# Audio tower on one core: low parts of batch 0 directly behind its normalisation, and new written-out orders of work on four engines

## The chip, the cores and the metric

One core of a Trainium2 chip runs the whole kernel in one launch. The metric is the time of one execution on the device in microseconds; before the change the median of three is 401.07 us. The engines run in parallel, each through its own queue of instructions, and wait for each other through semaphores: TensorE (PE, with its weight loads as PEld), VectorE (DVE), ScalarE (ACT), GpSimd (POOL) and SyncE (SP), whose queue issues most DMA transfers.

## The reference

Input x is 16 batches x 4 channels x 375 positions. Three parts follow one another.

1. Nine blocks of a dilated convolution with 3 taps, each `x = x + bn(relu(conv(x)))`, then a projection from 4 to 64 channels: a tensor of 16 x 375 x 64.
2. Attention on the layer norm of that: `h = h + attn(layernorm(h))`. The attention normalises again, computes q, k and v for 8 heads of 32, a gate `sigmoid(x @ W_gate.T + b_gate)`, a softmax over 375 x 375 scores per head, applies the gate and projects back to 64.
3. A layer with eight experts: `h = h + ffn(layernorm(h))`. Eight gates per token, `sigmoid(logit) > 0.5`, choose which expert matrices are added; the sum's signs (64 x 64 per token) are multiplied with the signs of the token, and the result is scaled. There are 256 possible gate patterns, so the kernel holds a table with the signs for each pattern.

## The kernel before

**Prologue (to about 35 us).** The nine convolution blocks run for all batches at once, and on TensorE the table of signs is computed between them. The projection to 64 channels is written in three parts (`PARTS`, L331): batches 0 to 2, 3 to 8, and 9 to 15. The result, already centred, is `cen`.

**Roots of the layer norms.** The reciprocal deviations are a power of -0.5 on GpSimd: `deviations` (L1074) computes `stat[2:4]` from arguments that VectorE writes in `deviation_args` (L891: one row sum over the squares and two small operations). Batch 0 and batches 1 to 2 are done first; the others are done in groups of `LATE` (L332): 3 to 5, 6 to 10, 11 to 15. Their squares are computed on GpSimd (`square_late`, L1085). `normalise` (L363) is seven operations per batch: it writes the normalised values in two fp16 parts, `zsp`. Their first four multiply, the rest add or subtract. VectorE does batches 0, 1 and 2, GpSimd the later ones (`next1` to `next4` in its list).

**The steps.** A software pipeline of 19 steps (s = -2 to 16 and two more) works on several batches at once. In step s, stage T transposes batch s+2 (`tokT`), stage P projects batch s+1 (q0, q1, k0, k1, gate0, gate1, v0, v1, v2), stage A does the attention of batch s, F ends batch s-1 (`final`, its norm, gate logits, gathers from the table), X does batch s-2 (six products, six reductions) and Y writes batch s-3. So step -2 holds T alone, step -1 T and P, step 0 T, P and A, step 1 also F, step 2 also X, and step 3 everything. Steps 16 and on use short lists (`TENSOR_TAIL` and so on).

**The order of work** is written out by hand: `TENSOR`, `SCALAR`, `VECTOR` and `GPSIMD` (L57 to L72) name the pieces in the order in which each engine does them within a step. Each step has 24 scores (8 heads x 3 tiles of 125 queries), numbered 0 to 23: TensorE writes score k into one of five banks, VectorE takes its row maximum (`max`, L1021), ScalarE its exponential (`exp`, L790), which frees the bank. TensorE is two scores ahead of its own list (`AHEAD`), so the last two entries `score` of a step are scores 0 and 1 of the next batch. Four scores form a group g. VectorE inverts its sums (`inverse`), GpSimd scales v by them (`values`, L1107), TensorE multiplies with the probabilities (`attend`, L618). The first `inverse`, `values` and `attend` of a list belong to group 5 of the batch before. `gate_old` and `gate_new` apply the gate to each half of the heads.

**q and k.** TensorE computes a projection into one of two `work` banks, ScalarE copies it as fp16 (`high`, L724), VectorE writes what is missing as a second fp16 (`low`, L935), which frees the bank. Four DMAs of SP for q and four for k (`stack_rows`, L345) then bring high and low parts of each head under each other in `stack`; a batch's scores wait for all eight (L655). The two `work` banks alternate, and each use waits for the use before it in its bank to be freed; class `Banks` works that out from the lists.

**The table** is combined on VectorE behind maxima 4, 6, 8 and 10 of step 0 (`table_part`, L1023), stored to memory, and read back by indirect DMAs of GpSimd (`gather0` to `gather2`).

Step -1 goes through the same four lists as every step, and does those pieces of them whose stages are on. In the prologue's end before the change, VectorE normalises batches 0 and 1 and computes the arguments of the first late group ahead of its steps (L914 to L918); behind the list of step -1 follow the arguments of the second group, the normalisation of batch 2, and the arguments of the third (L1043 to L1050). GpSimd does all three late powers ahead of its steps (L1092 to L1097).

## Time and profile before

| | us |
|---|---|
| median of the three runs (400.8 to 406.07) | 401.07 |
| the profiled execution, of which all rows here are | 401.14 |
| its span, first to last instruction | 399.3 |
| mean granted clock of TensorE, share of full | 0.989 |
| PE busy, share of the span | 364.9, 91% |
| DVE busy | 352.5, 88% |
| ACT busy | 330.6, 83% |
| POOL busy | 263.3, 66% |

The shares are means over stages with different limits. The kernel has a start without attention, a first step of attention, a long run of equal steps and an end; the rows further down are cut by these stages. Busy time of an engine counts an instruction from start to end, and neighbours overlap by some hundredths of a microsecond up to 0.1 us.

### The profile page before, as it was taken

To read this page: it belongs to the slowest core of one execution; us is meant where nothing else is said; L and a number is where in the kernel's file an instruction comes from. 1 tells how busy PE (TensorE), PEld (TensorE's weight loads), DVE (VectorE), ACT (ScalarE), POOL (GpSimd) and SP (SyncE) were. 2 spreads that over 40 slices of the span, in tenths; PEclk is the share of its full clock that TensorE was granted. 3 is DMA by queue.
4 is the path that set the end of the run, shared out by engine and by line. 5 is a ranking of instruction groups with operands and counts; after the bars stand their busy time and mean duration, and the time that the engine had idled before them with its cause. 6 is when DMAs were issued, how large, how long until landed. Compare 5 with 4: busy or idle time off the path is not lost.

```text
span 399.3 us, 9466 instructions
## 1 busy us (share of the span) xinstructions
PE 364.9 (91%) x3136; PEld 214.8 (54%) x3136; DVE 352.5 (88%) x871; ACT 330.6 (83%) x1046; POOL 263.3 (66%) x428
## 2 busy tenths in 40 slices
PE   8998658989999999999999999999999999998795
PEld 3444324444656565656565656565656565645364
DVE  5679797979999999999999999999999999999443
ACT  2655377999999999999999999999999999987210
POOL 5546794466686868686868686868686464657550
PEclk9999898999999999999999999999999999999999
DMA  7200424235454635354535453545354535341331
GB/s 147 33 1 0 156 78 182 79 106 208 137 186 135 191 134 191 134 170 152 189 135 185 139 184 139 181 137 185 139 183 139 184 139 183 135 137 59 112 130 48
DMA packets 29868, 54.73 MB, mean 137 GB/s; under 512 B 4362, under 2 KB 23130, under 8 KB 29819
## 3 DMA queue, kind: packets, MB, share of 16 engines
q1 hardware_dynamic: 22826, 28.90, 21.5%
q0 software_dynamic: 6912, 25.17, 19.2%
q8 instruction: 25, 0.41, 0.4%
q14 instruction: 25, 0.20, 0.1%
q10 hardware_dynamic: 80, 0.05, 0.0%
HBM read 26.95 MB, written 2.58 MB: 74 GB/s over the span
## 4 chain that ended last, share of the span: by engine, by line
PE 42%; DVE 27%; ACT 20%; POOL 5%; issue 4%; DMA 1%; SPq 1%; POOLq 0%; DVEq 0%; ACTq 0%
DVE mx L1021 16%; ACT probs L790 14%; PE attend L618 6%; PE scores L636 6%; PE work L566 5%; PE work L596 5%; ACT qk L724 5%; DVE entry L961 4%; POOL stat L1078 3%; PE scores L459 2%; PE work L554 2%; PE work L453 2%; PE work L585 2%; PE work L545 2%; PE scores L482 2%
## 5 line engine op out<-in xcount | busy, mean ns | idle before, releaser
L790 ACT ACTIVATE probs<-scores,mx 125x375 f32<-125x375 f32 x384 | 218.7, 587 | 6.6 <-DVE mx L1021 6.4
L1021 DVE TENSOR_REDUCE mx<-scores 125x1 f32<-125x375 f32 x384 | 189.9, 533 | 1.8 <-PE scores L636 1.6
L636 PE MATMUL scores<-stack 128*125 128x375 f16 x384 | 114.3, 340 | 9.4 <-ACT probs L790 8.8
L790 ACT ACTIVATION_READ_ACCUMULATOR probs<-scores,mx 125x1 f32 x384 | 84.6, 220 | 0.0
L1134 POOL DMA_INDIRECT entry<-sign_table,idx x48 | 48.3, 1006 | 51.8 <-DVE idx L970 32.4
L636 PEld LDWEIGHTS scores<-stack 128*125 128x125 f16 x384 | 49.5, 136 | 59.1 <-ACT probs L790 50.4
L618 PE MATMUL attend<-probs,vn 125*32 125x375 f32 x768 | 77.7, 491 | 3.5 <-POOL vn L1107 3.3
L1107 POOL TENSOR_TENSOR vn<-vv,ri 125x128 f32<-125x128 f32 x96 | 46.8, 493 | 46.1 <-DVE ri L1007 39.3
L961 DVE TENSOR_TENSOR entry<-entry,sgn 125x1024 f16<-125x1024 f16 x96 | 69.5, 730 | 5.3 <-DMA entry<-sign_table,idx 5.3
L596 PE MATMUL work<-ident,entry 125*128 125x125 f16 x720 | 52.3, 218 | 2.1 <-DVE entry L961 1.7
L596 PEld LDWEIGHTS work<-ident,entry 125*128 125x128 f16 x720 | 45.0, 98 | 11.4 <-DVE entry L961 7.5
L545 PE MATMUL work<-znT,wh 128*128 128x375 f16 x96 | 31.6, 330 | 5.4 <-DVE qk L935 5.1
L935 DVE SCALAR_TENSOR_TENSOR qk<-work,qk 128x375 f16<-128x375 f32 x64 | 33.9, 532 | 2.6 <-ACT qk L724 2.5
L724 ACT ACTIVATE qk<-work 128x375 f16<-128x375 f32 x64 | 31.2, 488 | 5.4 <-PE work L548 5.4
L546 PE MATMUL work<-znT,wl 128*128 128x375 f16 x96 | 31.4, 327 | 0.0
L618 PEld LDWEIGHTS attend<-probs,vn 125*32 125x32 f32 x768 | 16.8, 108 | 26.9 <-issue 18.6
L732 ACT ACTIVATE gate<-work,gbh 128x375 f32<-128x375 f32 x32 | 19.1, 595 | 6.2 <-PE work L546 5.4
L566 PE MATMUL work<-wfh,att 128*125 128x65 f32 x192 | 23.1, 270 | 0.0
L1078 POOL TENSOR_TENSOR stat<-stat,half 125x30 f32<-125x30 f32 (+3 forms) x5 | 17.1, 3430 | 8.4 <-DVE stat L896 8.4
L566 PEld LDWEIGHTS work<-wfh,att 128*125 128x125 f32 x192 | 22.2, 189 | 0.0
L545 PEld LDWEIGHTS work<-znT,wh 128*128 128x128 f16 x96 | 11.2, 117 | 18.5 <-issue 10.0
L739 ACT ACTIVATE vv<-work 125x256 f32<-125x256 f32 x48 | 18.8, 393 | 2.5 <-PE work L556 0.8
(156 smaller groups left out, 601.9 us busy)
## 6 DMA issues: line engine op xcount, KB each, us to landing
stack<-qk SPq DMA_DIRECT2D x128, 187.5 KB, 2.3
out<-yo SPq DMA_DIRECT2D x16, 93.8 KB
sign_table<-table SPq DMA_DIRECT2D x1, 1024.0 KB, 4.2
entry<-sign_table,idx POOLq DMA_INDIRECT x48, 5.3
w<-in_w_in SPq DMA_DIRECT2D x2, 256.0 KB, 6.6
cw<-in_conv_w SPq DMA_DIRECT2D x1, 384.0 KB, 4.4
ow<-in_out_w SPq DMA_DIRECT2D x1, 260.0 KB
bits<-in_c_bits SPq DMA_DIRECT2D x1, 128.0 KB
```

The lines of the kernel that those rows point to most:

```text
L545: pe.matmul(o[:, 0:N], wh[:, col:col + 128], znT[:, src, :], start=True, stop=False)
L566: mm = pe.matmul(o[0:TP, (C + 1) * t:(C + 1) * (t + 1)], att[:, g, TP * t:TP * t + TP], wfh[:, g, :], start=False, stop=(g == HG - 1), ski ...
L596: mm = pe.matmul(pack(s, t, ring), entry[0:TP, t, 128 * k:128 * k + 128], ident[0:TP, 0:TP], start=(k == 0), stop=(k == 15), skip_group_ch ...
L618: mm = pe.matmul(attend[32 * h:32 * h + 32, 0:N], vn[:, g % SLOTS, h, :], probs[:, g % SLOTS, h, :], start=(g % TT == 0), stop=(g % TT == ...
L636: pe.matmul(scores[0:TP, (24 * b + k) % SB, 0:N], slots[:, 0, i, hg, TP * t:TP * t + TP], slots[:, 1, i, hg, :], start=True, stop=True).th ...
L724: act.activation(qk[:, 2 * (i // 2), i % 2, :], work[:, ring.bank(name), 0:N], ACT.Copy, scale=(-SCALE if i < 2 else 1.0)).then_inc(high_r ...
L790: act.activation(probs[:, g % SLOTS, i, :], scores[0:TP, (24 * s + k) % SB, 0:N], ACT.Exp, scale=-1.0, bias=mx[:, g % SLOTS, i:i + 1], acc ...
L935: dve.scalar_tensor_tensor(qk[:, 2 * (i // 2) + 1, i % 2, :], work[:, ring.bank(name), 0:N], (-SCALE if i < 2 else 1.0), qk[:, 2 * (i // 2 ...
L961: dve.tensor_tensor(e, e, signs.unsqueeze(2).to_broadcast([TP, C // 2 // LOW, PAIRS, LOW]), ALU.mult).then_inc(prod_ready, 1)
L1021: dve.tensor_reduce(mx[:, k // 4 % SLOTS, k % 4:k % 4 + 1], scores[0:TP, (24 * s + k) % SB, 0:N], AX.X, ALU.min).then_inc(max_ready, 1)
L1107: pool.tensor_tensor(vn[:, g % SLOTS], vv[which][:, t, 128 * hg:128 * hg + 128].rearrange("p (h d) -> p h d", d=D), ri[:, g % SLOTS, :].un ...
L1134: pool.indirect_dma_start(entry[:, t, :], None, stored_table, bass.IndirectOffsetOnAxis(ap=idx[s % 2][:, t:t + 1], axis=0)).then_inc(gathe ...
```

## The change

- The four lists hold the same pieces in another order.
- Step -1 has lists of its own. On TensorE q1, q0, k0, k1, then v0, v1, v2, gate0, gate1, two scores (0 and 1 of batch 0), and the transposition of batch 1 last; ScalarE likewise without scores; VectorE the four low parts alone; GpSimd nothing.
- VectorE no longer normalises batch 1 and no longer computes the first late arguments ahead of the steps: both follow behind the low parts of step -1, ahead of the second group's arguments and the normalisation of batch 2.
- `LATE` has four groups: 3 to 5, 6 to 10, 11 to 13, 14 to 15. The squares of the last two are computed on GpSimd in step 0, at the place of `output`. Their arguments follow behind maximum 4 of steps 1 and 2 on VectorE, and their powers stand at the place of `output` of steps 1 and 2 on GpSimd, where `output` itself does nothing before step 3.

```diff
 TENSOR = """
-    score sum score q0 q1 score attend score k0 score score score gate0 score final score k1 attend gate1 score score
-    score v1 attend v2 score red0 red1 score score zT score red2 logit score attend score v0 score red3 tokT score red4
-    score score score red5 score attend attend
+    score score sum score q1 q0 attend score gate0 score score k0 score final gate1 score score v1 k1 score score v2
+    attend red0 score score red1 score red2 zT score score attend logit score score red3 score v0 score attend score
+    score red4 tokT score red5 score attend attend
     """.split()
 SCALAR = """
-    sum exp q0 exp q1 exp exp k0 exp exp gate0 exp exp square k1 exp gate1 exp v1 exp exp exp v2 exp zT exp exp exp exp
-    v0 exp exp exp tokT packed exp exp exp sign
+    exp sum exp q1 q0 exp exp gate0 k0 exp exp exp square gate1 exp v1 k1 exp v2 exp exp exp exp exp zT exp exp exp exp
+    sign exp exp v0 exp tokT exp exp packed exp
     """.split()
 VECTOR = """
-    max max max inverse max prod0 q0 max q1 gate_old max inverse k0 max max max final max inverse variance k1 prod1 max
-    max max max max inverse prod2 max prod3 max index max inverse max prod4 max max prod5 inverse gate_new max max max
+    max max max inverse max max prod0 q1 q0 gate_old max inverse max max k0 max final prod1 variance prod2 max inverse
+    k1 max max max max max max max prod3 inverse max index inverse max max prod4 max prod5 inverse gate_new max max max
     """.split()
 GPSIMD = """
-    next1 values output values next2 next3 next4 values norm values gather0 gather1 values values gather2
+    next1 values output values next2 norm values next3 values next4 gather0 values gather1 values gather2
     """.split()
+FEATURES = ("q0", "q1", "k0", "k1")
+TENSOR_HEAD = [n for n in TENSOR if n in FEATURES] + "v0 v1 v2 gate0 gate1 score score tokT".split()
+SCALAR_HEAD = [n for n in SCALAR if n in FEATURES] + "v0 v1 v2 gate0 gate1 tokT".split()
+VECTOR_HEAD = [n for n in VECTOR if n in FEATURES]
+GPSIMD_HEAD = []
 TENSOR_TAIL = "sum attend final red0 zT logit red1 red2 red3 red4 red5".split()
 SCALAR_TAIL = "sum square sign zT packed".split()
 VECTOR_TAIL = "inverse gate_old final variance prod0 norm prod1 prod2 index prod3 prod4 prod5".split()
@@ -112,20 +117,19 @@
         for s in range(-2, STEPS):
-            late = s >= B
             now = lambda n: n in USES and STAGE[n] in stages(s) and not (n == "red0" and s > B)
-            for name in SCALAR_TAIL if late else SCALAR:
+            for name in SCALAR_TAIL if s >= B else SCALAR_HEAD if s == -1 else SCALAR:
                 use = FREED_AS.get(name, name)
                 if now(use) and use in FREED_BY_ACT:
                     by_act += 1
                     self.frees[s, use] = by_act
-            for name in VECTOR_TAIL if late else VECTOR:
+            for name in VECTOR_TAIL if s >= B else VECTOR_HEAD if s == -1 else VECTOR:
                 use = FREED_AS.get(name, name)
                 if now(use) and use not in FREED_BY_ACT:
                     by_dve += 1
                     self.frees[s, use] = by_dve
             pack = None
-            for name in TENSOR_TAIL if late else TENSOR:
+            for name in TENSOR_TAIL if s >= B else TENSOR_HEAD if s == -1 else TENSOR:
                 if now(name):
                     bank = next(k for k in order if k != pack)
                     order.remove(bank)
@@ -329,7 +333,7 @@
 
 
         PARTS = ((0, FIRST), (FIRST, 9), (9, B))
-        LATE = ((3, 6), (6, 11), (11, B))
+        LATE = ((3, 6), (6, 11), (11, 14), (14, B))
         LATER = (scores[:, 0, :], scores[:, 1, :] if SB == 5 else work[:, 2, :], work[:, 1, :], work[:, 0, :], attend[:], scores[:, 0, :])
         EARLY = scores[0:TP, SB - TT:SB, :]
 
@@ -639,8 +643,9 @@
                 if s == B:
                     pe.wait_ge(exp_done, 24 * B)
                 busy = BUSY_TAIL if s == B else BUSY_LAST if s > B else {}
-                k = g = 0
-                for name in TENSOR if s < B else TENSOR_TAIL:
+                g = 0
+                k = SCORES - AHEAD if s == -1 else 0
+                for name in TENSOR_TAIL if s >= B else TENSOR_HEAD if s == -1 else TENSOR:
                     if name in busy and (name not in STAGE or STAGE[name] in st) and not (name == "sum" and s < B + 2):
                         keep_busy(busy[name], scores[:, 0, :])
                     if name == "score":
@@ -662,7 +667,7 @@
                             sum_queries(s, g - 1)
                         g += 1
                     elif STAGE[name] in st:
-                        if name == FIRST_USE:
+                        if name == (TENSOR_HEAD[0] if s == -1 else FIRST_USE):
                             pe.wait_ge(work_act, ring.freed_before("tokT"))
                         todo[name]()
                         if at(s, -1) and name == QK[-1]:
@@ -792,7 +797,7 @@
                                    accum_out=rs[:, g % SLOTS, i:i + 1]).then_inc(exp_done, 1)
 
                 k = 0
-                for name in SCALAR if s < B else SCALAR_TAIL:
+                for name in SCALAR_TAIL if s >= B else SCALAR_HEAD if s == -1 else SCALAR:
                     if name == "exp":
                         if "A" in st:
                             exponential(k)
@@ -911,11 +916,8 @@
             deviation_args(1, FIRST, 2)
             dve.wait_ge(h_copied_v, 2)
             dve.wait_ge(ln_p, 1)
-            for b in range(2):
-                for part in range(1, 5):
-                    normalise(dve, b, b, part)
-            dve.wait_ge(sq_done, 1)
-            deviation_args(*LATE[0], 3)
+            for part in range(1, 5):
+                normalise(dve, 0, 0, part)
 
             def table_part(i):
 
@@ -1013,7 +1015,7 @@
                                              ALU.mult).then_inc(gated, 1)
 
                 k = g = 0
-                for name in VECTOR if s < B else VECTOR_TAIL:
+                for name in VECTOR_TAIL if s >= B else VECTOR_HEAD if s == -1 else VECTOR:
                     if name == "max":
                         if "A" in st:
 
@@ -1022,6 +1024,9 @@
                                               AX.X, ALU.min).then_inc(max_ready, 1)
                         if at(s, 0) and k in (4, 6, 8, 10):
                             table_part(k // 2 - 2)
+                        if s in (1, 2) and k == 4:
+                            dve.wait_ge(sq_done, s + 2)
+                            deviation_args(*LATE[s + 1], s + 4)
                         k += 1
                     elif name == "inverse":
                         if g == 0 and "F" in st:
@@ -1041,13 +1046,15 @@
                     elif STAGE[name] in st:
                         todo[name]()
                 if at(s, -1):
+                    for part in range(1, 5):
+                        normalise(dve, 1, 1, part)
+                    dve.wait_ge(sq_done, 1)
+                    deviation_args(*LATE[0], 3)
                     dve.wait_ge(sq_done, 2)
                     deviation_args(*LATE[1], 4)
                     dve.wait_ge(work_act, ring.freed_before("tokT"))
                     for part in range(1, 5):
                         normalise(dve, 2, 0, part)
-                    dve.wait_ge(sq_done, 3)
-                    deviation_args(*LATE[2], 5)
                 if s == B + 2:
                     output_last()
 
@@ -1092,9 +1099,7 @@
             square_late(0)
             square_late(1)
             deviations(*LATE[0], 3)
-            square_late(2)
             deviations(*LATE[1], 4)
-            deviations(*LATE[2], 5)
 
             def step(s, par, st, ring):
                 nxt = 1 - par
@@ -1155,7 +1160,7 @@
                                        ALU.add).then_inc(y_ready, 1)
 
                 g = 0
-                for name in GPSIMD if s < B else GPSIMD_TAIL:
+                for name in GPSIMD_TAIL if s >= B else GPSIMD_HEAD if s == -1 else GPSIMD:
                     if name == "values":
                         if g == 0 and "F" in st:
                             scale_values(s - 1, GROUPS - 1, nxt)
@@ -1169,6 +1174,11 @@
                         if "F" in st and not (s == B - 1 and name == "gather2"):
                             gather(int(name[-1]))
                     elif name == "output":
+                        if s == 0:
+                            square_late(2)
+                            square_late(3)
+                        if s in (1, 2):
+                            deviations(*LATE[s + 1], s + 4)
                         if "Y" in st and s < B + 2:
                             output()
                     elif name == "norm":
```

## Rows read from the trace of the kernel before

**Rows 1.** Busy time by stage: start:end, length, then engines (instructions), PEclk, DMA share, GB/s.
```profile
50.20:71.75 21.55, 15.35 (x97) 7.07 (x95) 18.63 (x38) 16.81 (x55) 14.94 (x16) 0.92 0.32 120
71.75:90.64 18.89, 16.79 (x131) 8.89 (x127) 15.68 (x43) 18.38 (x61) 10.58 (x20) 1.00 0.32 113
90.64:110.70 20.06, 19.42 (x183) 11.34 (x175) 19.43 (x50) 19.26 (x63) 12.78 (x23) 1.00 0.50 168
110.70:130.76 20.06, 19.42 (x185) 11.99 (x181) 19.40 (x49) 19.39 (x64) 14.82 (x28) 1.00 0.48 158
351.40:399.30 47.90, 37.46 (x344) 23.05 (x340) 29.61 (x73) 19.52 (x67) 23.42 (x38) 0.98 0.27 91
```

**Rows 2.** Timeline of DVE, 35 to 54 us: start, length, operation, count [idle before, releaser].
```profile
35.55 1.29 DVE L384 TENSOR_TENSOR zsp<-cen,stat 125x192 f16<-125x192 f32 x1 [0.54 <-POOL stat L1078]
36.76 1.94 DVE L385 TENSOR_TENSOR zn<-cen,stat 125x192 f32<-125x192 f32 x1
...
39.96 0.74 DVE L893 TENSOR_REDUCE stat<-sq 125x9 f32<-125x576 f32 x1
...
40.89 1.00 DVE L935 SCALAR_TENSOR_TENSOR qk<-work,qk 128x375 f16<-128x375 f32 x2
...
44.98 0.55 DVE L935 SCALAR_TENSOR_TENSOR qk<-work,qk 128x375 f16<-128x375 f32 x1 [1.73 <-ACT qk L724]
...
46.80 0.36 DVE L384 TENSOR_TENSOR zsp<-cen,stat 125x192 f16<-125x192 f32 x1
...
48.74 1.14 DVE L893 TENSOR_REDUCE stat<-sq 125x15 f32<-125x960 f32 x1
...
50.28 1.91 DVE L1021 TENSOR_REDUCE mx<-scores 125x1 f32<-125x375 f32 x4
...
53.02 1.22 DVE L925 SCALAR_TENSOR_TENSOR table<-sg 128x1024 f16<-128x1024 f16 x1
```

**Rows 3.** Timeline of ACT, 37 to 62 us.
```profile
37.92 0.96 ACT L724 ACTIVATE qk<-work 128x375 f16<-128x375 f32 x2 [0.74 <-PE work L548]
...
61.82 0.57 ACT L732 ACTIVATE gate<-work,gbh 128x375 f32<-128x375 f32 x1 [2.48 <-PE work L546]
```

**Rows 4.** Timeline of PE, 41 to 60 us.
```profile
41.49 0.33 PE L545 MATMUL work<-znT,wh 128*128 128x375 f16 x1 [3.13 <-DVE qk L935]
...
59.60 1.43 PE L618 MATMUL attend<-probs,vn 125*32 125x375 f32 x8 [2.85 <-POOL vn L1107]
```

**Rows 5.** The stack DMAs of batch 0, 41 to 50 us: the issues, and issue to landing.
```profile
L348 SPq DMA_DIRECT2D stack<-qk x8: 602/611/674, 41.9 to 47.6; - x8
...
DMA to landing us min/median/max: 2.2/2.4/3.8
```

**Rows 6.** Timeline of POOL, 35 to 60 us.
```profile
35.48 3.00 POOL L1090 TENSOR_TENSOR sq<-cen 125x576 f32<-125x576 f32 x2
41.06 3.22 POOL L1078 TENSOR_TENSOR stat<-stat,half 125x18 f32<-125x18 f32 x1 [2.58 <-DVE stat L896]
...
46.95 10.24 POOL L1078 TENSOR_TENSOR stat<-stat,half 125x30 f32<-125x30 f32 x2 [0.93 <-DVE stat L896]
...
58.08 1.47 POOL L1107 TENSOR_TENSOR vn<-vv,ri 125x128 f32<-125x128 f32 x1
```

**Rows 7.** Timeline of DVE in a full step, 145 to 158 us.
```profile
145.06 0.18 DVE L966 SCALAR_TENSOR_TENSOR bits<-work,power 125x24 f32<-125x24 f32 x1 [0.19 <-PE work L585]
...
157.96 0.36 DVE L945 TENSOR_TENSOR c<-work,cen 125x192 f32<-125x192 f32 x1 [0.41 <-PE work L566]
```

**Rows 8.** Timeline of PE in the same step.
```profile
147.26 0.49 PE L536 MATMUL work<-ident,zsp 125*128 125x125 f16 x6
...
156.19 0.37 PE L636 MATMUL scores<-stack 128*125 128x375 f16 x1 [0.24 <-ACT probs L790]
```

**Rows 9.** Timeline of ACT in the same step, and the page's group of the exponentials.
```profile
148.65 0.81 ACT L769 ACTIVATE znT<-work 128x750 f16<-128x750 f16 x1
...
L790 ACT ACTIVATE probs<-scores,mx 125x375 f32<-125x375 f32 x384 | 218.7, 587 | 6.6 <-DVE mx L1021 6.4
```

## The prediction

> **What bounds the kernel now.** I read the busy time by stage first, cut where the first row maximum of a step starts. Steps 0 and 1 take 21.55 and 18.89 us, step 2 and all to step 14 take 20.06 each (thirteen periods, from 90.64 to 351.4), and 47.9 us follow [rows 1]. In a full period PE, DVE and ACT are each busy 19.4 of 20.06 us: three engines at their limit at once, with 0.65 us of idle time each, while POOL has 5 us to spare. Step 0 is different: DVE is busy for 18.63 of 21.55 us, ACT for 16.81.
>
> Then the timelines ahead of step 0. The low parts of batch 0 can't start when their copies are there (the first about 38.4, the second 38.9 [rows 3]): DVE is still in the normalisation of batch 1, whose first two operations take 1.29 and 1.94 us instead of about 0.35, beside GpSimd's squares (35.48 to 38.48 [rows 6]), and then in the first late arguments. The low parts come at 40.89, and PE has waited 3.13 us for them [rows 2, 4]. The last ends at 45.53, the k DMAs follow, the first maximum is at 50.28. In step 0 the late powers hold GpSimd until 57.19, `values` of group 0 ends at 59.55, PE waits 2.85 us for it, and ACT 2.48 us for a gate that is queued on PE behind that [rows 3, 4, 6].
>
> **1. First maximum of batch 0.** With DVE free, its first two low parts follow their copies and end at 39.0 and 39.45 (0.55 for one, 0.46 apart). k0 on PE waits for the first: three matmuls 0.65 (0.33 for the first, 0.16 for each other), copy 0.5, low 0.55, so it ends at about 40.7, k1 at 41.2, against 45.53: 4.3 us earlier. On SP eight issues of 0.61 start at 39.45; the last lands 2.2 to 3.8 us after its start at 43.7, so at 46.0 to 47.5 [rows 5], and a score is there 0.4 later. DVE itself now owes, behind 41.2: normalisation of batch 1 (1.94, the distance from 46.80 to 48.74), arguments of the first group (0.93, 39.96 to 40.89), of the second (1.4, bounded by 48.74 to 50.28), batch 2 again 1.94: 6.2 us, to 47.4 [rows 2]. So DVE sets the start, at 47.4 and not 50.28: **-2.9 us** (-2.0 if the last DMA takes 3.8). The third group's arguments, which stood on this path, are gone from it.
>
> A port could spoil this. The squares are over by 38.5, so batch 1 is normalised without them. Batch 2 is normalised beside a late power, as before: its first operation took 0.36 at 46.80 with the power starting at 46.95, and all seven 1.94, so the power doesn't hold them up [rows 2, 6]. The Trainium skill's page SBUF — State Buffer (SBUF: two separate sides) speaks against it: a VectorE operation with two SBUF inputs and a GpSimd operation that reads SBUF exclude each other for the whole instruction. The rows show that beside the squares and not beside the power, and by the rule the first maximum would wait for the power's end (rival 3).
>
> **2. Step 0.** GpSimd gets the first arguments at 44.1 instead of 41.06, does powers of 3.22 and 5.14 (half of 10.24, minus overlap), to 52.5; `next1` 0.9 (57.19 to 58.08); squares of the last groups 1.9 (3.00 did 24 columns, 8 batches; here it is 15); `values` 0.4 to 1.47: 55.7 to 56.8 [rows 6]. PE asks for it behind eleven scores, not nine; the last of them needs exponential 7, whose maximum ends near 54.9 (eight maxima at 0.46, two table parts at 1.14, three low parts, from 47.4). So the wait of 2.85 shrinks to 0 to 1.2, and DVE doesn't see it: its maximum 13 is due only near 60. Step 0 then lasts what DVE works, 18.6, plus 0.7 for squares that meet table parts on the port (1.47 for a `values` beside one shows that stretch): 19.3 against 21.55. **-2.2 us** (between -0.7 and -2.9, when nothing stretches).
>
> **3. Steps 1 and 2.** DVE owes 0.93 for nine columns in step 1, out of 3.2 us that it idles there; ACT, busy 18.38 of 18.89, sets that step: 0 [rows 1, 2]. GpSimd's power of 3.22 can start only behind maximum 4 and the arguments, about 3.3 us into the step, and ends at 6.5; `attend` of group 0 is asked for at 7.3 or later and now stands two scores further back: hidden, and POOL's 8 idle us cover it; without that cover 3.2 us. In step 2 the arguments (six columns, under 0.93) meet a DVE at 19.43 of 20.06: **+0.6** (0 to 0.93). No step issues another DMA more or fewer; SP's queue holds the same stack DMAs and outputs.
>
> **4. The full period, thirteen times.** The idle time on DVE is its wait for `final` (0.41) and for the logits (0.19) [rows 7]. They belong to a ring: logits' bits at 145.06, maximum 17, ACT's exponentials 17 to 4 of the next step with what stands between, score 9 at 156.19, which PE waited for, then `final`, and a PE without a stop down to the next logits, 145.06 + 20.06 = 165.12 [rows 7, 8]. In the new order the bits stand behind maximum 17, so the ring enters ACT at exponential 18; `final` stands behind score 8, so it leaves ACT at exponential 3. Two exponentials (0.587 each [rows 9]) leave the ring; k0's copy leaves and gate0, whose bank `final` takes, enters, about even; one score, under 0.37, enters on PE. Ring: 20.06 - 1.17 + 0.37 = 19.3, or less. Then the 19.4 of work bound the period. The banks, the later `attend`s (exponential 12 needs that of group 0, 16 that of group 1) and `norm`, now ahead of `values` of group 1, fit by the same counting, but with tenths of slack each, and three engines at their limit don't interlock perfectly. Bounds: 20.06 unchanged and 19.4; I take 19.8, a little nearer the middle of the two than either: 13 x -0.25 = **-3.3 us**.
>
> **5. The end,** 47.9 us: the same work and short lists: 0 (-0.5 to +0.5).
>
> **Sum:** -2.9 - 2.2 + 0.6 - 3.3 = -7.8. The profiled execution took 401.14, 0.07 over the median: **393.4 us**.
>
> **Rivals.**
> 1. *Only the start gains.* The ring is opened, but a bank or a queue closes another of about the same length, as the equal busy times of three engines make likely: 401.14 - 4.5 = **396.6**. Chance 0.27.
> 2. *The period reaches the work of its engines,* 19.45, and no new wait is left: 401.14 - 4.5 - 7.9 = **388.7**. The shortened ring speaks for it, the three equal engines against it. 0.16.
> 3. *The power locks DVE out.* If each two-input operation of batch 2's normalisation waited for GpSimd's powers, the first maximum would come behind 52.5 and a second, about 53.5, 3.2 us later than now: the start gains nothing, 393.4 + 6.1 = **399.5**. The 0.36 beside a power speaks against it. 0.05. (It is the rule of the Trainium skill's page named above.) A period that grows by 0.2 gives 399.2 as well: 0.05.
> 4. *Slower by over 2%.* The place is `tokT`. Before, PE ended it at 147.75 and ACT took it at 148.65, 0.9 us of lead [rows 8, 9]. It moves back by three scores and behind red4, 0.9 to 1.6 us of PE, while ACT's place for it stays behind exponential 20; the lead is about used up, and every projection of the next step hangs on it. ACT would idle each step. From 0.35 us a step on it eats the start's gain; at 1.0 us a step, 401.14 - 4.5 + 13 = **409.6**. For it: the lead; against: a ring shortened by more. 0.05.
>
> **How the numbers follow.** The forecast has 0.42, on its own 391 to 396.5. Two in ten are left out by 389.5 to 398.5: half of rival 2, rival 3 with the longer period, and rival 4. A measurement of this kernel tells 2% from no change, so faster means under 393.1: rival 2 and 0.45 of the forecast, 0.35; slower 0.05; within 2% 0.60.
>
> **What the profile after would show.** The low parts end near 41.2, the first maximum is at 47.4, the two operations of batch 1 take 0.35; `values` of group 0 near 56; step 0 lasts 19.3; the period is 19.8 with no wait of DVE for `final`. A first maximum behind 50, ACT waiting for `tokT`, or an unchanged 20.06 would each make a step wrong.

## The result and the profile after

Both kernels were timed in four runs each, side by side. The changed kernel takes 388.54 us (388.44 to 388.81), the kernel before 401.91 (400.8 to 406.07): ratio 0.966, 95% interval 0.9618 to 0.9703. It is faster by 3.4%, and 4.9 us below the forecast of 393.4, 1.0 below the low end of its range. The profiled execution took 388.46 us, with a span of 386.7.

Busy time by stage of the kernel after: start:end, length, then busy time (instructions) of PE, PE's weight loads, DVE, ACT and POOL, PEclk, DMA share, GB/s. I cut at the maximum behind `gate_new`, the 22nd of a step, since the maxima of the next step follow it without a stop in both orders. The lines are step 0, the twelve periods, and one full period; the table has the other pieces.

```profile
48.45:67.67 19.22, 15.36 (x83) 7.00 (x82) 17.76 (x36) 16.24 (x51) 14.14 (x15) 0.82 0.36 135
...
107.00:338.06 231.06, 227.52 (x2174) 144.05 (x2173) 227.64 (x578) 229.14 (x756) 178.44 (x311) 1.00 0.49 168
...
126.27:145.52 19.25, 18.96 (x184) 12.00 (x183) 18.98 (x49) 19.09 (x64) 15.43 (x28) 1.00 0.49 167
```

The twelve periods of the kernel before in the same cut, and one of them:

```profile
109.13:349.86 240.73, 232.77 (x2170) 143.68 (x2167) 232.80 (x577) 232.30 (x756) 170.89 (x311) 1.00 0.48 161
129.20:149.25 20.05, 19.42 (x185) 11.99 (x182) 19.38 (x49) 19.39 (x64) 14.78 (x28) 1.00 0.50 162
```

Put side by side, and with what the forecast had for the same piece:

| piece | before | after | difference | forecast |
|---|---|---|---|---|
| to the first maximum | 50.28 | 48.45 | -1.83 | -2.9 |
| step 0 | 20.11 | 19.22 | -0.89 | -2.2 |
| step 1 | 18.89 | 19.15 | +0.26 | 0 |
| step 2 | 19.85 | 20.18 | +0.33 | +0.6, less a period's 0.25 |
| twelve periods | 240.73 | 231.06 | -9.67 | -3.0 |
| the end | 49.44 | 48.64 | -0.80 | 0 |
| span | 399.30 | 386.70 | -12.60 | -7.8 |

Three quarters of the gain is the period: 231.06 / 12 = 19.255 us, where it was 20.06 and the forecast had 19.8. That is the period of rival 2, to which I gave 0.16. The start brought 2.7 us, not 5.1.

**The start in the trace.** DVE, then PE, the stack DMAs' issues, and 2 us from 49 on as a window:

```profile
38.55 1.03 DVE L937 SCALAR_TENSOR_TENSOR qk<-work,qk 128x375 f16<-128x375 f32 x2 [3.44 <-ACT qk L729]
40.37 1.03 DVE L937 SCALAR_TENSOR_TENSOR qk<-work,qk 128x375 f16<-128x375 f32 x2 [0.78 <-ACT qk L729]
...
47.10 0.35 DVE L399 TENSOR_TENSOR zsp<-zn,zsp 125x192 f16<-125x192 f32 x1
48.45 2.36 DVE L1023 TENSOR_REDUCE mx<-scores 125x1 f32<-125x375 f32 x5 [0.99 <-PE scores L640]
...
48.04 0.53 PE L640 MATMUL scores<-stack 128*125 128x375 f16 x2 [3.68 <-DMA stack<-qk]
...
L352 SPq DMA_DIRECT2D stack<-qk x8: 603/610/1488, 39.6 to 45.1; - x8
...
49.00:51.00 2.00, 2.00 (x7) 0.82 (x6) 2.00 (x5) 1.84 (x5) 2.00 (x1) 0.50 0.00 0
```

The low parts end at 41.40, against 45.53 [rows 2], and DVE has paid what it owed at 47.45, both as forecast. But then it waits 0.99 us for a score, which waits for the last of eight DMAs. The issues take 0.61 us each but one, which takes 1.49; the last starts at 45.1. Behind the wait of 3.68 us PE is granted 0.50 of its clock (1.2 GHz) from 49 to 51.

**Step 0,** POOL and one table part of DVE:

```profile
44.30 8.28 POOL L1085 TENSOR_TENSOR stat<-stat,half 125x18 f32<-125x18 f32 x2 [5.81 <-DVE stat L901]
...
53.47 2.91 POOL L1097 TENSOR_TENSOR sq<-cen 125x576 f32<-125x576 f32 x2
56.35 0.40 POOL L1112 TENSOR_TENSOR vn<-vv,ri 125x128 f32<-125x128 f32 x1
...
54.05 1.66 DVE L927 SCALAR_TENSOR_TENSOR table<-sg 128x1024 f16<-128x1024 f16 x1
```

`values` of group 0 comes at 56.35, and PE no longer waits for it (2.85 us before [rows 4]). The squares take 2.91 us instead of the 1.9 that I took, and a table part beside them 1.66 instead of 1.22 [rows 2].

**The period.** The products' group of DVE from 130 to 230 us, before and then after, and from a full step after the places at which DVE waited before [rows 7]:

```profile
L961 DVE TENSOR_TENSOR entry<-entry,sgn 125x1024 f16<-125x1024 f16 x30 | 22.1, 738 | 0.0
```

```profile
L963 DVE TENSOR_TENSOR entry<-entry,sgn 125x1024 f16<-125x1024 f16 x31 | 21.3, 686 | 0.0
...
153.79 0.36 DVE L947 TENSOR_TENSOR c<-work,cen 125x192 f32<-125x192 f32 x1
...
161.28 0.18 DVE L968 SCALAR_TENSOR_TENSOR bits<-work,power 125x24 f32<-125x24 f32 x1
```

Neither of the last two lines has a bracket any more: the wait for `final` (0.41) and that for the logits (0.19) are gone. A product is shorter too, 686 ns for 738, 6 x 0.052 = 0.31 us a step; what stretched it before is read further down, with the halves of the ring. And PE no longer waits for an exponential ahead of a score (5.0 us in twelve periods before, 0.0 after); its largest wait is now one for `gate` ahead of a projection, 3.0 in twelve periods.

### The profile page after: what moved, and what is told of

It is laid out like the page before. It is cut to its first block, busy times and chain, and to the rows that moved or that the text cites. A ratio compares the mean times of both kernels' runs of the same rounds, so it can differ in the third digit from the quotient of the medians.

```text
span 386.7 us, 9471 instructions
## 1 busy us (share of the span) xinstructions
PE 359.2 (93%) x3136; PEld 214.2 (55%) x3136; DVE 345.3 (89%) x874; ACT 326.9 (85%) x1046; POOL 272.5 (70%) x430
## 3 DMA queue, kind: packets, MB, share of 16 engines
q0 software_dynamic: 6912, 25.17, 19.7%
## 4 chain that ended last, share of the span: by engine, by line
PE 55%; DVE 23%; ACT 12%; issue 3%; SPq 2%; DMA 2%; POOL 1%; POOLq 0%
PE attend L622 13%; PE scores L640 11%; DVE mx L1023 10%; PE work L600 9%; ACT probs L795 8%; DVE qk L937 4%; DVE entry L963 3%; PE work L457 2%; PE scores L463 2%; PE scores L486 2%; DVE att L1014 2%; PE work L558 2%; ACT gate L737 2%; PE work L589 2%; PE work L549 1%
## 5 line engine op out<-in xcount | busy, mean ns | idle before, releaser
L1023 DVE TENSOR_REDUCE mx<-scores 125x1 f32<-125x375 f32 x384 | 187.9, 534 | 3.3 <-PE scores L640 2.0
L640 PE MATMUL scores<-stack 128*125 128x375 f16 x384 | 110.6, 341 | 8.8 <-ACT probs L795 5.0
L795 ACT ACTIVATION_READ_ACCUMULATOR probs<-scores,mx 125x1 f32 x384 | 90.7, 236 | 0.0
L963 DVE TENSOR_TENSOR entry<-entry,sgn 125x1024 f16<-125x1024 f16 x96 | 65.5, 688 | 5.8 <-DMA entry<-sign_table,idx 5.8
L1139 POOL DMA_INDIRECT entry<-sign_table,idx x48 | 56.3, 1172 | 16.1 <-DVE idx L972 6.4
L1112 POOL TENSOR_TENSOR vn<-vv,ri 125x128 f32<-125x128 f32 x96 | 39.4, 411 | 28.3 <-DVE ri L1009 27.5
L600 PE MATMUL work<-ident,entry 125*128 125x125 f16 x720 | 54.6, 218 | 1.3 <-DVE entry L963 1.3
L1119 POOL TENSOR_TENSOR st<-st,half 125x3 f32<-125x3 f32 x16 | 20.0, 1247 | 28.2 <-DVE st L955 28.2
L1085 POOL TENSOR_TENSOR stat<-stat,half 125x12 f32<-125x12 f32 (+3 forms) x6 | 17.9, 2982 | 13.2 <-DVE stat L901 11.8
L552 PE MATMUL work<-one,add 128*128 128x375 f16 x64 | 21.0, 328 | 0.0
L744 ACT ACTIVATE vv<-work 125x256 f32<-125x256 f32 x48 | 19.7, 410 | 1.2 <-PE work L560 0.9
## 6 DMA issues: line engine op xcount, KB each, us to landing
stack<-qk SPq DMA_DIRECT2D x128, 187.5 KB
```

The lines of the kernel that those rows point to most:

```text
L600: mm = pe.matmul(pack(s, t, ring), entry[0:TP, t, 128 * k:128 * k + 128], ident[0:TP, 0:TP], start=(k == 0), stop=(k == 15), skip_group_ch ...
L640: pe.matmul(scores[0:TP, (24 * b + k) % SB, 0:N], slots[:, 0, i, hg, TP * t:TP * t + TP], slots[:, 1, i, hg, :], start=True, stop=True).th ...
L795: act.activation(probs[:, g % SLOTS, i, :], scores[0:TP, (24 * s + k) % SB, 0:N], ACT.Exp, scale=-1.0, bias=mx[:, g % SLOTS, i:i + 1], acc ...
L963: dve.tensor_tensor(e, e, signs.unsqueeze(2).to_broadcast([TP, C // 2 // LOW, PAIRS, LOW]), ALU.mult).then_inc(prod_ready, 1)
L1023: dve.tensor_reduce(mx[:, k // 4 % SLOTS, k % 4:k % 4 + 1], scores[0:TP, (24 * s + k) % SB, 0:N], AX.X, ALU.min).then_inc(max_ready, 1)
L1112: pool.tensor_tensor(vn[:, g % SLOTS], vv[which][:, t, 128 * hg:128 * hg + 128].rearrange("p (h d) -> p h d", d=D), ri[:, g % SLOTS, :].un ...
```

## The experiments

Each theory said beforehand what it expected. Kernels of one group below ran on the same chip. The time ahead of the first maximum differs by some 2.4 us between executions of the changed kernel, and the granted clock of TensorE tells the two cases apart. In 4 of the 16 profiles it was 0.50 (1.2 GHz) for 6.8 us, from 33.3 to 34.0 us on, though PE had been busy without a stop since 30. The kernel after, and then the same kernel run again:

```profile
35.00:37.00 2.00, 2.00 (x12) 0.87 (x10) 0.12 (x1) 1.58 (x4) 2.00 (x3) 1.00 0.00 0
```

```profile
35.00:37.00 2.00, 2.00 (x4) 0.86 (x3) 0.00 (x0) 0.93 (x2) 1.54 (x2) 0.50 0.00 0
...
50.83 1.00 DVE L1023 TENSOR_REDUCE mx<-scores 125x1 f32<-125x375 f32 x2 [0.76 <-PE scores L640]
```

The first low parts of batch 0 stand at 38.55 and 41.16, the first maximum at 48.45 and 50.83, and the executions took 388.46 and 390.33 us. With the old start this stretch cost little: in the one profile that has both (the half `index` of the ring, below) the low parts stand at 41.56 and the first maximum at 50.69, against 40.89 and 50.28 in the profile before, since DVE was busy until 40.9 anyway. So the change has put TensorE's clock on the path of the start: the -1.83 us hold where the clock stays up, and where it does not, the first maximum is no earlier than before the change. Why the clock fell there in some executions is not shown. Of kernels with one run I compare stages, not totals.

### Halves of the change, and the ring alone

**Only the new orders** (four lists; the low parts of batch 0, the heads and the late roots as before):

```
-TENSOR/SCALAR/VECTOR/GPSIMD = lists of before
+TENSOR/SCALAR/VECTOR/GPSIMD = lists of after        (no other line)
```

> The kernel before with the four new lists alone; step -1, the late groups and the normalisation of batch 1 as before. Theory A (the new orders give the period, the new start only shifts the first maximum): the period falls from 20.06 to 19.27 us, the first maximum stays near 50.3, the whole takes 401.1 - 10.5 = 390 to 391.5 us. Theory B (the period needs the new start too, because the engines enter the steps in another phase): the period stays above 19.6, the whole takes over 395.

391.76 us (389.45 to 392.24, four runs), ratio 0.9722 (0.9671 to 0.9773). DVE's first maximum and two period marks:

```profile
53.89 2.36 DVE L1021 TENSOR_REDUCE mx<-scores 125x1 f32<-125x375 f32 x5 [1.34 <-PE scores L636]
...
110.79 3.01 DVE L1021 TENSOR_REDUCE mx<-scores 125x1 f32<-125x375 f32 x6
...
130.05 3.00 DVE L1021 TENSOR_REDUCE mx<-scores 125x1 f32<-125x375 f32 x6
```

130.05 - 110.79 = 19.26: the orders give the whole period. Steps 0 to 2 take 18.75, 18.69 and 19.46. The start is worse than before, at 53.89, where I had expected 50.3: in the new lists k1 stands behind gate0, gate1 and v1, so that the last low part starts at 47.37 (before: 44.98), and PE was granted 0.50 of its clock from 41.5 to 48.3. So with the new orders the rest of the change (step -1's own lists, batch 1's normalisation and the roots moved) is worth 5.4 us of the first maximum, 53.89 to 48.45, and not 1.83.

**Everything but the new orders:**

```
-TENSOR/SCALAR/VECTOR/GPSIMD = lists of after
+TENSOR/SCALAR/VECTOR/GPSIMD = lists of before        (the rest of the change stays)
```

> The changed kernel with the four old lists: the new step -1, the four late groups and their places stay. Theory A: period 20.06, first maximum near 48.4 instead of 50.28, step 0 shorter by under 1 us: 398 to 399.5 us. Theory B: period below 20.0 and time below 397.

404.55 us (ten runs), ratio 1.0062 (1.0035 to 1.0088), 5 us more than I had expected. The profile is that of the slowest of the ten, 407.91 us. The first maximum is at 47.86, so the start's gain is there; then steps 0 to 2 take 21.74, 21.39 and 22.12 (before: 20.11, 18.89, 19.85), and the period is 20.06 again. The wait for the logits in step 1, in this kernel and then in the kernel before:

```profile
86.12 0.18 DVE L968 SCALAR_TENSOR_TENSOR bits<-work,power 125x24 f32<-125x24 f32 x1 [1.61 <-PE work L589]
```

```profile
85.56 0.18 DVE L966 SCALAR_TENSOR_TENSOR bits<-work,power 125x24 f32<-125x24 f32 x1 [1.47 <-PE work L585]
```

POOL stands 2.02 us for the arguments and then 3.23 for the power, but the wait for the logits was nearly as long before, so the price is not there. Steps 1 and 2 also hold a stretch each at half clock, 86.2 to 89.6 and 99.9 to 103.3, which the kernel before has not. The half `final` of the ring (below), which leaves the roots alone, has one such stretch in step 1, 84.5 to 88.0, and takes 19.84 there, where the half `index` takes 18.89 without it. So with the old lists steps 1 and 2 are 2.5 and 2.3 us longer; how much of that is the moved root and how much the clock is not separated.

**Only what the forecast called the ring,** as three edits of the old lists: `gate0` before `k0`, `final` behind another maximum and score, `index` behind another maximum and `sign` before `v0`:

```
 TENSOR  ... score attend score [-k0-] +gate0+ score score [-score gate0-] +k0+ score final score ...
 SCALAR  ... exp exp [-k0 exp exp gate0 exp exp-] +gate0 k0 exp exp exp exp+ square ... +sign+ v0 ... exp exp exp [-sign-]
 VECTOR  ... inverse [-k0 max max max final max-] +max max k0 max final max+ inverse ... prod3 max +max+ index [-max-] ...
```

> The kernel before with three edits to its lists and nothing else: gate0 ahead of k0 and final one score earlier, the index behind one more maximum, the sign ahead of exponential 18. This opens the ring that the prediction names. Ring theory: the waits of VectorE for final (0.41) and for the logits (0.19) go, and the period falls by 0.4 to 0.65 us to 19.4 to 19.7; the stretched products (0.95 and 0.79) stay. Rival (the saving comes from the place of GpSimd's work beside the products): the period stays within 0.15 of 20.06.

393.97 us in one run. Period marks, and the products:

```profile
128.80 2.94 DVE L1021 TENSOR_REDUCE mx<-scores 125x1 f32<-125x375 f32 x6
...
148.31 1.00 DVE L1021 TENSOR_REDUCE mx<-scores 125x1 f32<-125x375 f32 x2
...
L961 DVE TENSOR_TENSOR entry<-entry,sgn 125x1024 f16<-125x1024 f16 x31 | 21.0, 678 | 0.0
```

19.51, which is below the 19.4 + 0.4 that I had allowed an imperfect interlock: three small edits give 0.55 of the 0.80 us. But they did two things. Both waits of the ring are gone, and against my expectation so is the stretch of the products (678 ns for 738, 0.36 us a step), so the 0.55 is not the ring's alone. The other 0.25 comes with the rest of the new orders.

**The changed kernel with the old list of GpSimd:**

```
 GPSIMD = """
-    next1 values output values next2 norm values next3 values next4 gather0 values gather1 values gather2
+    next1 values output values next2 next3 next4 values norm values gather0 gather1 values values gather2
```

> The changed kernel with the old list of GpSimd alone. Ring theory: GpSimd has slack, the period grows by no more than 0.15 us from 19.27. Rival: the products on VectorE are stretched again (0.95 instead of 0.68 for one or two of the six) and the norm comes late, and the period grows by 0.3 us or more.

404.07 us in one run, and a period of 20.32 (129.47 to 149.79; 20.29 is the mean of twelve), where my ring theory allowed 0.15 more than 19.27. A product beside POOL's normalisation, `norm`, and PE behind it:

```profile
138.11 0.97 DVE L963 TENSOR_TENSOR entry<-entry,sgn 125x1024 f16<-125x1024 f16 x1
...
138.49 1.00 POOL L399 TENSOR_TENSOR zsp<-zn,zsp 125x192 f16<-125x192 f32 x1
...
143.50 0.55 POOL L1129 TENSOR_TENSOR zsg<-z,zsg 125x192 f16<-125x192 f32 x1
...
144.10 0.34 PE L578 MATMUL work<-ident,zsg 125*128 125x125 f16 x3 [0.86 <-POOL zsg L1129]
```

`norm` ends at 144.05 with this list, 14.6 us behind the period's mark; in the kernel after it ends 13.15 behind it. PE waits 0.86 us for it ahead of `zT`, and DVE 0.79 for a score behind that. The products are stretched again as well, 734 ns for 686 between 130 and 230 us, some 0.3 us a step. So an engine with 3.8 us of idle time in each period costs 1.04 us a period by its order alone: about three quarters by a piece that comes 1.4 us late, the rest by meeting the products.

### The start, taken apart

**The changed kernel with its late roots back** (batches 11 to 15 as one third group, its squares ahead of the second power, its arguments ahead of the first maximum):

```
-LATE = ((3, 6), (6, 11), (11, 14), (14, B))
+LATE = ((3, 6), (6, 11), (11, B))
 DVE, step -1, behind normalise(2):  + dve.wait_ge(sq_done, 3); deviation_args(*LATE[2], 5)
 POOL, head:  deviations(*LATE[0], 3) + square_late(2)  deviations(*LATE[1], 4) + deviations(*LATE[2], 5)
```

> The changed kernel with the late groups as before the change: three of them, the third's squares and power on GpSimd ahead of step 0, its arguments on VectorE behind the normalisation of batch 2. Theory A (the moved roots shorten step 0, because values of group 0 waits for GpSimd's powers): GpSimd is held to about 59.5, attend of group 0 comes 2 to 3 us later than at 58.27, steps 1 and 2 lose their arguments (0.9 and 0.8 us), and the whole is 1 to 3 us slower than 388.5. Theory B (the later attend of the new lists gives enough room): step 0 keeps its length, steps 1 and 2 get shorter, the whole is equal or up to 1 us faster.

392.27 us in one run. PE's first score and DVE ahead of its first maximum:

```profile
50.37 0.53 PE L640 MATMUL scores<-stack 128*125 128x375 f16 x2 [3.02 <-DMA stack<-qk]
...
52.28 1.15 DVE L898 TENSOR_REDUCE stat<-sq 125x15 f32<-125x960 f32 x1 [1.84 <-POOL sq L1096]
```

The score is there at 50.4 and the first maximum comes 3.3 us later, at 53.63, since the third group's arguments stand ahead of it: 1.84 us for squares that this kernel puts behind the first power, then 1.35 of work. So moving the roots is what lets the early low parts pay. This profile has the half clock from 34.0 on, so its like is the changed kernel run again, with the first maximum at 50.83: the roots ahead of it cost 2.8 us there, and 1.9 of the whole (392.27 against the 390.33 of that execution, on another chip). Steps 0 to 2 take 19.21, 18.62 and 19.46, against 19.22, 19.15 and 20.18 of the kernel after: the moved roots cost 0.53 us in step 1 and 0.72 in step 2, and bring step 0 nothing that can be told (18.82 in the kernel run again).

**Only the roots moved, all else as before:**

```
-LATE = ((3, 6), (6, 11), (11, B))
+LATE = ((3, 6), (6, 11), (11, 14), (14, B))
 POOL, "output":  + step 0: square_late(2), square_late(3);  steps 1, 2: deviations(*LATE[s + 1], s + 4)
 DVE, steps 1, 2 behind maximum 4:  + deviation_args(*LATE[s + 1], s + 4)      (and gone from the head)
```

> The kernel before with the late groups of the change alone: four groups, squares of the last two in step 0, their arguments and powers in steps 1 and 2; old lists, old step -1. Theory A (as the prediction priced it): step 0 shorter by 2 us, steps 1 and 2 together longer by 0.6: 399 to 400 us. Theory B (in the old order the power stands ahead of values of group 0, whose attend is asked for two scores earlier, so it stalls TensorE in steps 1 and 2): steps 1 and 2 together 4 us longer than 38.95, the whole 402 to 405 us.

403.52 us in one run. Step 0 takes 18.76 instead of 20.11, and steps 1 and 2 take 20.76 and 20.59 instead of 18.89 and 19.85: -1.35, then +1.9 and +0.7. In step 1:

```profile
84.33 0.34 PE L574 MATMUL work<-ident,zsg 125*128 125x125 f16 x3 [1.03 <-POOL zsg L1123]
```

The power pushes `norm` back and PE waits 1.03 us for `zsg`, as with GpSimd's old list; DVE's 1.62 for the logits were 1.47 before. This step 1 too has a stretch at half clock, 87.0 to 90.4, and by the halves of the ring (19.84 and 18.89) about half of its 1.9 us may be that. Step 2 has none, and its +0.7 is what the roots cost with the new lists too. So that the new order, in which `norm` stands earlier, takes price away can hold for step 1 alone, where the roots cost 0.53 with it.

**ScalarE issues the k DMAs of batch 0** (four on each queue):

```
 SP:   for r in range(4) if b > 0 or i == QK_FIRST else ():  stack_rows(sp, ...)
+ACT, step -1, behind the last copy of q and k:
+      act.wait_ge(work_dve, ring.freed(LOWS[3]))
+      for r in range(4): stack_rows(act, stack[1 - par], r, 1 - QK_FIRST)
```

> The changed kernel, with the four k DMAs of batch 0 issued by ScalarE behind its copies of q and k, beside SP's four for q. Theory A (the eight issues of SP, 6.06 us one behind the other, set the first score at 48.04): all land by 46.5, VectorE is free at 47.4 and starts there, 1.0 us earlier; the whole 387 to 388 us. Theory B (the transfers themselves, at 257 to 296 GB/s, set it): they land no earlier than 47.5 and nothing is gained.

388.62 us in one run, the first maximum at 48.48. The issues on ACT's queue and their landing, ACT's next copy, PE's weight load for the first score, and DMA share by window:

```profile
L352 ACTq DMA_DIRECT2D stack<-qk x4: 607/686/1134, 41.5 to 43.6; - x4
...
DMA to landing us min/median/max: 2.6/3.2/3.9
...
44.76 0.66 ACT L744 ACTIVATE vv<-work 125x256 f32<-125x256 f32 x2 [3.86 <-issue]
...
47.51 0.21 PEld L640 LDWEIGHTS scores<-stack 128*125 128x125 f16 x1 [0.29 <-DMA stack<-qk]
...
43.00:45.00 2.00, 0.00 (x0) 0.00 (x0) 1.97 (x6) 0.24 (x1) 0.62 (x1) 1.00 0.97 345
46.00:47.00 1.00, 0.84 (x5) 0.41 (x5) 1.00 (x5) 0.93 (x3) 1.00 (x1) 0.94 0.07 24
```

The bulk of the transfers ends earlier: here only 0.07 of the DMA engines is left busy from 46 to 47, in the kernel after it is 0.79. But the last DMA, issued at 43.6, lands 3.9 us later, at 47.5, and the weight load of the first score waits for it; its matmul follows at 47.92. ACT's issuing also holds its copies of v up by 3.86 us, and PE gets to its last projections late. So theory B's number came out: not before 47.5, and nothing gained. The last landing is 7.8 us behind the first issue (39.70), and that was so with all eight issues on SP in the kernel with everything but the new orders (39.63, and the first score at 47.45, as its last DMA landed). Issuing in a row is slow: in nine profiles eight took 6.06 to 6.57 us, not 8 x 0.61 = 4.9, while four took 2.57 here. But that the queue, and not the transfers, holds the last landing isn't shown.

**All late squares ahead of the powers:**

```
 POOL, head:  square_late(0) square_late(1) + square_late(2) square_late(3)
 POOL, step 0, "output":  - square_late(2) square_late(3)
```

> The changed kernel with the squares of the last two late groups on GpSimd directly behind the first two groups' squares, where it idles 5.8 us, instead of in step 0. Port theory (the squares took 2.91 instead of 1.9 us in step 0 and a table part 1.66 instead of 1.2): the table part returns to 1.2, values of group 0 comes at about 53.5, step 0 shortens by 0.4 to 1 us: about 388. Rival (step 0 is held by the slow start of TensorE and ScalarE, not by the port): under 0.3 us.

388.08 us in one run. A table part of step 0:

```profile
54.19 1.22 DVE L927 SCALAR_TENSOR_TENSOR table<-sg 128x1024 f16<-128x1024 f16 x1
```

The stretch is gone (1.22 for 1.66), `values` of group 0 comes at 53.92, 2.4 us earlier, and step 0 takes 19.26 us (48.15 to 67.41), as after. Neither was what set the length of step 0.

### The whole kernel again, with a filled gap, and the ring in halves

**The kernel after, unchanged:**

```
(no edit)
```

> The changed kernel itself, for comparison on this chip: 388 to 390 us, ratio to the kernel before 0.965 to 0.970.

389.39 us (387.90 to 390.66, four runs), ratio 0.9676 (0.9634 to 0.9719), on another chip. Steps 0 to 2 take 18.82, 19.14 and 20.18. So step 0 differs by 0.4 us between two executions of one kernel (it is the shorter where the first maximum comes late), and a difference of that size isn't told apart there.

**Early squares, and 18 filling matmuls ahead of the first score:**

```
-                                for _ in range(WARM):
+                                for _ in range(18):
 POOL: the squares as in the kernel above
```

> The changed kernel with the late squares behind the first two groups' squares, and with 18 instead of 4 filling matmuls ahead of the first scores, which keep TensorE busy while it waits 3.68 us for the DMAs of q and k. Clock theory (the half clock from about 48 to 52.5 us, behind that wait, delays q1, q0 and the scores of step 0): the granted clock stays 1.00 there, step 0 shortens by 0.5 to 1.5 us beside the 0.4 of the squares, the whole is 387 to 387.8 where the changed kernel has 388.5. Rival (TensorE has room in step 0): the clock stays up and the time is that of the squares alone, 0.4 under the changed kernel.

390.94 us (387.55 to 393.41, four runs), ratio 0.9683 (0.9622 to 0.9745). The clock holds:

```profile
50.00:52.00 2.00, 1.84 (x14) 0.90 (x11) 1.64 (x6) 0.58 (x1) 2.00 (x2) 1.00 0.02 5
```

It is 1.00 around the first maximum (50.93), where the kernel after has 0.50, and step 0 takes 18.77, within 0.05 of the 18.82 of the kernel after on the same chip. The total isn't separable from it either, and the 0.5 to 1.5 us of the clock theory did not come. Half clock is not gone from this step 0: a stretch of 3.4 us stands at 64.7, where the kernel run again has 6.8 us from 50.4 on. So what the half clock right behind the wait costs in step 0 is no more than the 0.4 us by which the step varies anyway. That holds for this place alone: the stretch at 34 us costs the start 2.4.

**Half of the ring, `final`** (gate0 before k0, `final` behind another maximum and score; `index` and `sign` as before):

```
 TENSOR, VECTOR up to "final": as in the ring's kernel;  SCALAR  ... exp exp [-k0 exp exp gate0-] +gate0 k0 exp exp+ ...
```

> The kernel before with the first edit of the ring kernel alone: gate0 ahead of k0, k0's low part two maxima later, final one score earlier; index and sign where they were. Ring theory: one exponential leaves the ring, which is enough to bring it under VectorE's work: the wait for final goes, the period is 19.5 to 19.7. Rival (both ends are needed): 19.8 or more.

398.36 us in one run; period 19.82 (109.23 to 129.05), and not the 19.5 to 19.7 of the ring theory.

```profile
L961 DVE TENSOR_TENSOR entry<-entry,sgn 125x1024 f16<-125x1024 f16 x30 | 22.3, 742 | 0.0
```

The waits for `final` and for the logits are gone; the products keep their stretch, with a mean of 742 ns.

**The other half, `index`** (`sign` before `v0`, `index` one maximum later):

```
 SCALAR  ... zT exp exp exp exp +sign+ v0 exp exp exp tokT packed exp exp exp [-sign-]
 VECTOR  ... prod3 max +max+ index [-max-] inverse ...
```

> The kernel before with the other two edits of the ring kernel alone: index behind one more maximum, sign ahead of exponential 18. Ring theory: the same, by the other end: the wait for the logits goes, the period is 19.5 to 19.7. Rival: the wait for final of 0.41 stays, and the period is 19.8 or more.

398.85 us in one run; period 19.86 (109.63 to 129.49), a miss of the same size. The wait for `final`, the products, and one of them beside POOL; then the same product in the kernel before:

```profile
118.61 0.36 DVE L945 TENSOR_TENSOR c<-work,cen 125x192 f32<-125x192 f32 x1 [0.44 <-PE work L566]
...
L961 DVE TENSOR_TENSOR entry<-entry,sgn 125x1024 f16<-125x1024 f16 x30 | 20.2, 675 | 0.0
...
148.07 0.94 POOL L1134 DMA_INDIRECT entry<-sign_table,idx  x1 [0.53 <-PE work L596]
...
148.14 0.68 DVE L961 TENSOR_TENSOR entry<-entry,sgn 125x1024 f16<-125x1024 f16 x1
```

```profile
147.51 0.94 POOL L1134 DMA_INDIRECT entry<-sign_table,idx  x1 [0.71 <-PE work L596]
148.47 0.95 POOL L1107 TENSOR_TENSOR vn<-vv,ri 125x128 f32<-125x128 f32 x2
...
147.86 0.95 DVE L961 TENSOR_TENSOR entry<-entry,sgn 125x1024 f16<-125x1024 f16 x1
```

The wait for `final` stays at 0.44, that for the logits is gone, and the products' stretch is gone too, mean 675. A gather alone does not stretch a product: here it runs beside one from end to end and takes 0.68. In the kernel before a gather ran beside it as well, and `values` (L1107) started 0.61 us into it: 0.95. That holds over the twelve periods: the products that overlapped a gather alone took 0.68 (22 here, 11 in the kernel before), the 11 of before into which `values` came behind it took 0.95 or 0.96. What the meeting costs isn't fixed: in the kernel after `values` starts 0.52 us into a product as well, and those took 0.70 or 0.71. So the halves give -0.24 and -0.20, by different means, and together -0.55, a tenth more than their sum.

### Is VectorE's work the bound?

**One more reduction of a score in every step,** in the kernel after and in that before:

```
 dve.wait_ge(scored, 24 * s + k + 1)
+if k == 12:
+    dve.tensor_reduce(spare[:], scores[0:TP, (24 * s + k) % SB, 0:N], AX.X, ALU.min)
```

> The changed kernel with one row maximum more per step on VectorE, ahead of maximum 12, into a spare tile that nobody reads. If VectorE's work bounds the period, it grows by the whole 0.455 us from 19.26 to 19.7 or 19.75, in 16 steps 7 us. If TensorE or ScalarE bound it, by under 0.25.

> The kernel before with the same extra maximum. If its period is VectorE's work plus waits that the ring makes, the extra maximum stands between final and the logits and eats the wait of 0.19 for them first: 20.06 grows by 0.1 to 0.3. If VectorE's work bounded the kernel before as well, by 0.455.

393.86 and 403.95 us, one run each. A period and a line of DVE, first in the kernel after with the reduction, then in the kernel before with it:

```profile
128.80:148.31 19.51, 19.23 (x185) 12.04 (x183) 19.44 (x51) 19.37 (x64) 15.36 (x28) 1.00 0.48 166
```

```profile
129.30:149.58 20.28, 19.55 (x185) 11.97 (x182) 19.80 (x50) 19.61 (x64) 14.76 (x28) 1.00 0.48 159
138.01 0.36 DVE L946 TENSOR_TENSOR c<-work,cen 125x192 f32<-125x192 f32 x1 [0.41 <-PE work L567]
```

The reduction keeps DVE 0.455 us longer busy. It costs 0.25 us a period in the kernel after (19.505 for 19.255) and 0.23 in that before (20.285 for 20.06). Had DVE alone been the bound in the kernel after, it would have been 0.455; DVE went from 0.27 us of idle time to 0.07 and gave the rest to the period. In the kernel before the wait for `final` stays at 0.41, and that for the logits (0.19) is gone: the reduction, which stands between the two, has used it up first, and 0.455 less 0.19 is near the 0.23 that the period grew.

## Why the forecast was wrong, point by point

**1. First maximum: -1.83 for -2.9; a term of the sum was mis-sized.** Right were the low parts (41.40 for 41.2), the 0.35 of batch 1's operations, and DVE's debt (47.45 for 47.4). Wrong was the last DMA. I priced eight issues at 0.61 and had the last start at 43.7; it started at 45.1, since issues in a row start 0.65 us apart and one of the eight takes 1.49. The score came at 48.04, past the 47.9 of my later bound. The before's row, 602/611/674 [rows 5], has no such issue; its last four DMAs had to wait for the low parts of k at 45.53. That this pause is the reason isn't shown: two kernels with such a pause still have an issue of 1.18 or 1.45 us. The forecast also had no term for TensorE's clock ahead of batch 0's low parts, though the early low parts made the start wait for PE and ACT there: with half clock the gain is gone (50.83). On the port: DVE's 14 operations of two batches took 0.35 to 0.36 us each, the seven of batch 2 beside powers that held POOL for 8.28 us from 44.30. So rival 3 is out. The Trainium skill's page SBUF — State Buffer (SBUF: two separate sides) lets a VectorE operation with two SBUF inputs and a GpSimd operation that reads SBUF run only one after the other; beside these powers the trace doesn't agree (0.35 us each), beside the squares it shows some of it (1.66 for 1.22).

**2. Step 0: -0.89 for -2.2; a step failed.** Right was that `values` of group 0 comes at 55.7 to 56.8 (56.35) and that PE stops waiting for it. Wrong was "step 0 then lasts what DVE works". DVE works 17.76 us of 19.22; 0.70 of its idle time is a wait for a score at 65.19, 0.49 and 0.16 are waits for exponentials, all near the step's end. PE in turn waited 1.26 us for an exponential at 62.11, and ACT 0.97 for a maximum at 61.39, while DVE did its table part and low part. So the maxima, exponentials and scores form a ring of their own while DVE's extra work comes in lumps. That chain is read from the waits; no run took the table parts out. The squares were mis-sized too (2.91 for 1.9), but the run with early squares shows that it cost nothing. The new orders alone and the moved roots alone bring step 0 to 18.75 and 18.76, and in both PE's wait for `values` is gone: each opens it, and together they can't bring it twice.

**3. Steps 1 and 2.** The roots cost +0.53 and +0.72 against the same kernel without them, where I had 0 and +0.6. Step 2 was right. In step 1 "ACT sets the step, DVE idles" was too simple: work put behind maximum 4 delays the maxima that ACT needs next, whatever DVE idles later. That is the likely reason; only the size is shown. Whether the cover that I named counts, `attend` two scores further back and POOL's idle time, is open: without it the moved roots cost +1.9 and +0.7, but part of the 1.9 may be half clock, and the 0.7 of step 2 is the same with it.

**4. The period: 19.255 for 19.8; the step that missed most.** Over twelve periods it is 6.7 us too little, of which the start's shortfall hides a part. The ring was there: both its waits go with the edits made for it. But opening it alone (the half `final`) gives 0.24 us, and with the 0.55 of all three edits go 0.36 us a step by which the products are shorter, which the forecast did not have. Two things failed. First, the floor. I took the busy time of 19.4 as work that no order could shorten. It isn't: 0.31 us of DVE's is the stretch of products into which GpSimd's `values` or other arithmetic comes (up to 0.96 for 0.68), and the order decides whether they meet. DVE's busy time fell to 18.98, ACT's and PE's to 19.09 and 18.96; why these two fell isn't shown. Second, the discount: "three engines at their limit don't interlock perfectly" had no row behind it. The period after is 0.16 above the busy time of its busiest engine, where it was 0.65. The rest of the orders, beyond the ring, is worth 0.25, and GpSimd's list is a condition of it, at 1.04 us a period. I had named that for `norm` only as a slack of tenths.

**5. The end: -0.80 for 0; a step failed.** "The same work and short lists" overlooked that the end begins with step 15, which still runs the full lists in their new order. Its 22nd maximum starts 18.78 us behind the first cut before (349.86), and 17.57 behind it after (338.06):

```profile
368.64 1.45 DVE L1021 TENSOR_REDUCE mx<-scores 125x1 f32<-125x375 f32 x3
```

```profile
355.63 1.44 DVE L1023 TENSOR_REDUCE mx<-scores 125x1 f32<-125x375 f32 x3
```

The new orders alone have 17.56 there, and everything but the new orders 18.78, so these 1.2 us are the orders'. What follows took 0.4 us longer; that part stays open.

**The rivals.** Rival 1 (a closed ring at once) is out, rival 2's period is what happened. That its 388.7 lies so near 388.54 is luck: its start gained 2.4 us too much, its period floor of 19.45 was 2.3 too high over the twelve periods, and it had none of the 0.8 of the end. Rival 4's place, `tokT`, did become a wait, but a small one: ACT idles 1.4 us for it in twelve periods, 0.12 each, where it idled 0.0 before. The chance for rival 2 was too low for what spoke for it: a ring counted at 19.3 "or less".

**What stays open:** which of the three engines bounds the last 0.2 us of the period after (DVE's work counts for about half of itself there), the other 0.25 us of the new orders, what follows step 15, what decides how long a product is held when it meets `values`, and why TensorE's clock falls at 34 us in some executions. No version was found that is shown to beat the changed kernel.

## What to carry to other kernels

A busy time is no floor: ask of each group whether its mean is that of the operation alone, and what it runs beside, before taking it as the least a period can be. When a wait of the busiest engines is traced as a ring over several engines and the ring comes out at or under the work, forecast the work, and give the discount only where a row shows what would stop it. An engine with idle time still has due times: it is read from who waits next for its work, and moving a piece by 1.4 us cost most of 1 us a period here. A start that is made to follow a copy more closely also follows the clock of the engine ahead of it: look at the granted clock there, in more than one execution.
